# Four joined changes to a graph network kernel: first loads, early exponentials, rows moved to ScalarE, fewer VectorE instructions

## What was changed

The start: ACT loads only the weights, biases and node features of node stage 0 first (6 loads on a semaphore of their own), the other 42 loads after that stage's third group and after the zeroing of `spread_wide`; the digits of the source indices and the one-hot marks of the first 20 groups are made before node stage 0, and ACT issues the stores of its tables. The last node stages: the differences for the exponentials of a group are made in the group before, the factor 1/sum is multiplied into the two exponentials and no longer into the features, ReLU moves into ACT's copy out of PSUM (stage 4) or into the addition (stage 5), and ACT applies the last normalisation. The sorted pass: ACT forms the messages of the last 3 of 14 rows in 12 instructions. Fewer DVE instructions: the 14 one-row compares of a sorting group are two wide operations on bf16 rows, its held rows move behind the ranks and the places, and in the edge passes the copy of the chain flags is left out while ACT writes the kept maximum, the carried maximum and the chain costs. The diff, cut to its core (`M0` is 20, `low_rows` is stored in bf16):

```diff
+        lows = [hot(msg, s * ntile // 2, P) for s in range(2)]
...
-            sp.wait_ge(zero_tile, 5)
-            chunks(ew, "edge_weight", ew_in)
-
-
             sp.wait_ge(zeros_ready, 1)
             wide = spread_wide.rearrange("(p c) d -> p c d", c=CH)
             for g in range(NG):
                 sp.dma_start(wide[:, g * B:(g + 1) * B, :].rearrange("p b d -> p (b d)"), zeros).then_inc(zeroed, 16)
+            sp.wait_ge(zero_tile, 5)
+            chunks(ew, "edge_weight", ew_in)
...
+            load_first(WA[0][:, 0:D], a["L0_gnn_W1"])
+            load_first(WA[0][:, D:2 * D], a["L0_gnn_W4"])
+            load_bias(load_first, "L0_gnn_b1")
+            load_bias(load_first, "L0_gnn_b4")
+            load_first(X[:, 0:NB - 1, :], a["x"][0:(NB - 1) * P, :].rearrange("(b p) d -> p b d", p=P))
+            load_first(X[0:ROWS, NB - 1, :], a["x"][(NB - 1) * P:N, :])
+
+            def load_rest():
+
+                for name in BIAS:
+                    if name not in ("L0_gnn_b1", "L0_gnn_b4"):
+                        load_bias(load, name)
...
+            def save_first_tables(g):
+
+                act.wait_ge(n_stage, g + 1)
+                act.dma_start(table[0].rearrange("(b p) w -> p b w", p=P)[:, grp(g), :],
+                              stage[:, 0:KB * GW[0]].rearrange("p (b w) -> p b w", b=KB)).then_inc(tab_saved, 16)
+                act.dma_start(dst_table[0].rearrange("(b p) w -> p b w", p=P)[:, grp(g), :],
+                              zslot(0, g)[:, 0:KB * ZW[0]].rearrange("p (b w) -> p b w", b=KB)).then_inc(dtab_saved, 16)
...
+                def scale_tail(g):
+
+                    act.wait_ge(weighed, g + 1)
+                    for j in range(AR, B):
+                        for h in range(4):
+                            w = h * (B + 1) + j + 1
+                            m = act.activation(psA[:, msg_at[j] + 33 * h:msg_at[j] + 33 * (h + 1)], srows[g % 3][:, j + 1, 33 * h:33 * (h + 1)],
+                                               ACT.Copy, scale=exqs[g % 2][:, w:w + 1])
+                    m.then_inc(tail_scaled, 1)
+
                 exponentials(0)
                 for g in range(NG):
+                    scale_tail(g)
...
+                def exponentials(g):
+
+                    act.wait_ge(exp_asked, KG * (ph - 4) + g + 1)
+                    act.activation(small[:, 4 - 2 * (g % 2), 0:56], small[:, 3 - 3 * (g % 2), 0:56], ACT.Exp).then_inc(exp_done, 1)
...
+                def normed(g):
+
+                    act.wait_ge(n_norm, KG * 5 + g + 1)
+                    for b in range(KB):
+                        m = act.activation(X[:, g * KB + b, :], mixed[g % 2][:, b, :], ACT.Identity, scale=small[:, 10, b:b + 1], bias=small[:, 9, b:b + 1])
+                    m.then_inc(n_stage, 1)
...
-                        call(small[:, 4, 0:56], small[:, 3, 0:56], ACT.Exp)
+                    if ph == 4:
+                        turned(ACT.Relu)
+                        if g < KG - 1:
+                            exponentials(g + 1)
...
+                    if ph == 0 and g:
+                        save_first_tables(g - 1)
+                    if ph == 0 and g == ZS - 1:
+                        act.wait_ge(zeroed, 16 * NG)
+                        load_rest()
...
+                            act.wait_ge(sums_saved[s], it * 16 + (16 + 16 * IT * TURN[ph]))
+                            mx3, sc3, nf3 = (t[:, 0:n].rearrange("p (h b) -> p h b", h=H) for t in (mx, sc, nf))
+                            S3 = sums[:, s * B * W:(s + 1) * B * W].rearrange("p (b w) -> p b w", b=B)
+                            m = act.activation(S3[:, :, F:F + H].rearrange("p b h -> p h b"), mx3[:, :, 1:B + 1], ACT.Copy)
+                            if g < NG - 1:
+                                act.activation(sc3[:, :, 0], mx3[:, :, B], ACT.Copy)
+                                m = act.activation(nf3[:, :, 1:B + 1], cont[:, (g + 1) * B:(g + 2) * B].unsqueeze(1).to_broadcast([P, H, B]),
+                                                   ACT.Copy, scale=BIG, bias=-BIG)
+                            m.then_inc(next_ready, 1)
...
-            def build(holds, g):
+            def build(g):
 
                 s, ce = g % 2, slice(g * B, (g + 1) * B)
-                link(cp(lowg[:, :], lowb[:, ce]))
+                if g % 7 == 0:
+                    note(cp(lowg, lowb[:, g * B:(g + 7) * B]))
                 tt(hotL[s], lowb[:, ce].unsqueeze(1).to_broadcast([P, P, B]), numbers, ALU.is_equal)
                 tt(hotH[s], highb[:, ce].unsqueeze(1).to_broadcast([P, NB, B]), numbers[:, 0:NB, :], ALU.is_equal)
                 dve.wait_ge(low_landed[s], 16 * (g // 2 + 1))
                 tt(hotT[s], lows[s], nodep.unsqueeze(2).to_broadcast([P, B, P]), ALU.is_equal)
-                if g:
-                    dve.wait_ge(held_copied, g)
-                    dve.wait_ge(dst_landed[s], 16 + 16 * IT + 16 * (g // 2))
-                for j in range(B):
-                    m = stt(same[s][:, j, :], lows[s][:, j, :], lowg[:, j:j + 1], earlier, ALU.is_equal, ALU.mult)
-                    if g:
-                        hold_row(holds, g, j)
-                m.then_inc(built, 1)
+                dve.wait_ge(dve_step, st.value())
+                link(tt(same[s], lows[s], lowg[:, g % 7 * B:(g % 7 + 1) * B].unsqueeze(2).to_broadcast([P, B, P]), ALU.is_equal))
+                tt(same[s], same[s], earlier.unsqueeze(1).to_broadcast([P, B, P]), ALU.mult).then_inc(built, 1)
...
+                held_next = g < NG - 1
                 dve.wait_ge(ranks_done, g + 1)
-                for lo, hi, at in RANKS:
+                for k, (lo, hi, at) in enumerate(RANKS):
                     m = tt(picked[:, lo:hi, :], psA[:, at:at + (hi - lo) * NB].rearrange("p (b w) -> p b w", w=NB),
                            hotH[s][:, :, lo:hi].rearrange("p w b -> p b w"), ALU.mult)
-                link(m)
-                link(red(spot[:, :], picked))
+                    if k == 0 and held_next:
+                        hold_row(holds, g + 1, 0)
+                note(m)
+                if held_next:
+                    hold_row(holds, g + 1, 1)
+                dve.wait_ge(dve_step, st.value())
+                note(red(spot[:, :], picked))
+                if held_next:
+                    hold_row(holds, g + 1, 2)
+                dve.wait_ge(dve_step, st.value())
                 if g >= 2:
                     dve.wait_ge(sort_out[s], 16 * B * (g // 2))
                 cp(place[:, s, :], spot[:, :]).then_inc(place_ready, 1)
+                if held_next:
+                    for j in range(3, B):
+                        hold_row(holds, g + 1, j)
...
+            source_digits()
+            for g in range(M0):
+                s, ce = g % 2, slice(g * B, (g + 1) * B)
+                if g >= 2:
+                    dve.wait_ge(hist_used, g - 1)
+                tt(dhotL[s], lowb[:, ce].unsqueeze(1).to_broadcast([P, P, B]), numbers, ALU.is_equal)
+                tt(dhotH[s], highb[:, ce].unsqueeze(1).to_broadcast([P, NB, B]), numbers[:, 0:NB, :], ALU.is_equal).then_inc(hist_ready, 1)
+            dve.wait_ge(hist_used, M0)
+            dve.wait_ge(loaded_first, 16 * FIRST_LOADS)
...
-                    tt(msgp[:, 0:B * F].rearrange("p (b h d) -> p b h d", b=B, h=H), h4(srows[g % 3][:, 1:B + 1, 0:F], H),
-                       eq[:, :, 1:B + 1].rearrange("p h b -> p b h").unsqueeze(3).to_broadcast([P, B, H, d1]), ALU.mult).then_inc(sorted_used, 1)
+                    tt(msgp[:, 0:AR * F].rearrange("p (b h d) -> p b h d", b=AR, h=H), h4(srows[g % 3][:, 1:AR + 1, 0:F], H),
+                       eq[:, :, 1:AR + 1].rearrange("p h b -> p b h").unsqueeze(3).to_broadcast([P, AR, H, d1]), ALU.mult).then_inc(sorted_used, 1)
...
+                def ask_exponentials(g):
+
+                    dve.wait_ge(nrow_in[g % NS], nrow_at(ph, g))
+                    mR = nrows[g % NS][:, 0:KB * SW[ph - 1]].rearrange("p (b w) -> p b w", b=KB)[:, :, F:F + 4]
+                    own = aux[:, grp(g), D:D + 4]
+                    asked = small[:, 3 - 3 * (g % 2), 0:56]
+                    link(tt(sm(5, 4), mR, own, ALU.max))
+                    tt(asked[:, 0:28].rearrange("p (b h) -> p b h", h=4), mR, sm(5, 4), ALU.subtract)
+                    tt(asked[:, 28:56].rearrange("p (b h) -> p b h", h=4), own, sm(5, 4), ALU.subtract).then_inc(exp_asked, 1)
...
-                        mR = R[:, :, F:F + 4]
-                        own = aux[:, grp(g), D:D + 4]
-                        e1 = small[:, 4, 0:28].rearrange("p (b h) -> p b h", h=4)
-                        e2 = small[:, 4, 28:56].rearrange("p (b h) -> p b h", h=4)
-                        link(tt(sm(5, 4), mR, own, ALU.max))
-                        link(tt(small[:, 3, 0:28].rearrange("p (b h) -> p b h", h=4), mR, sm(5, 4), ALU.subtract))
-                        ask(tt(small[:, 3, 28:56].rearrange("p (b h) -> p b h", h=4), own, sm(5, 4), ALU.subtract))
```

(108 more changed lines are left out.)

161 lines of the change are left out of this document (101 added, 60 removed).

## The computation

```python
# layer 0, gated sum over the edges of a node
theta = x[dst] - x[src]
w = sigmoid(relu(theta @ W1 + b1) @ W2 + b2)
out = segment_sum(w * theta, dst) + indeg * (x @ W4 + b4)
# layer 1, attention of 4 heads over edges grouped by src (row = src, col = dst)
val_exp = exp(val - segment_max(val, row)[row]) * edge_val
agg = segment_sum(val_exp * h_neigh[col], row) / segment_sum(val_exp, row)
# layer 2, attention of 8 heads over edges grouped by dst, then a feed-forward block
# layer 3, two attention layers of 4 heads over edges grouped by dst, each node its own neighbour too
e = exp(e - m[dst]); out = segment_sum(e * h[src], dst) / segment_sum(e, dst) + b
```

## The kernel as it stood

| what | value |
|---|---|
| time, median of 3 runs (lowest to highest) | 7957.04 us (7937.19 to 7993.11) |
| the profiled execution's own time | 7987.04 us |
| its span in the trace | 7985.3 us, 38138 instructions |
| DVE busy | 4857.6 us (61%), 12287 instructions |
| POOL busy | 4266.9 us (53%), 4445 instructions |
| PE busy | 1286.4 us (16%) |
| ACT busy | 796.5 us (10%), 2200 instructions |
| granted TensorE clock, mean | 0.53 |
| moved by DMA | 1058.93 MB, 133 GB/s |

### One profiled run, no edit

One profiled execution on the slowest core, in us unless ns is written; L12 is line 12 of the kernel. 1 busy time (PEld: TensorE's weight loads), 2 busy tenths in 40 slices (PEclk: granted clock), 3 DMA queues, 4 the chain that ended last, 5 costly groups with the idle time before them and its releaser, 6 DMA issues. The chain is left out here.

```text
span 7985.3 us, 38138 instructions
## 1 busy us (share of the span) xinstructions
PE 1286.4 (16%) x8049; PEld 1113.8 (14%) x8049; DVE 4857.6 (61%) x12287; ACT 796.5 (10%) x2200; POOL 4266.9 (53%) x4445
## 2 busy tenths in 40 slices
PE   5100000133333333333000000171000002000000
PEld 4100000133333333332000000051000001000000
DVE  5676777675665554997677777644444445444446
ACT  0121222210000000111000000061000000000001
POOL 1665666545554544004555555525666667666664
PEclk9555555555555555555555555585555555555555
DMA  8554555332332322773455555302333332333332
GB/s 337 164 167 159 178 174 167 102 105 104 119 109 102 112 103 83 282 279 122 156 166 170 172 174 171 121 16 72 99 97 97 98 100 62 99 96 100 99 99 73
DMA packets 338952, 1058.93 MB, mean 133 GB/s; under 512 B 99541, under 2 KB 163137, under 8 KB 331294
## 3 DMA queue, kind: packets, MB, share of 16 engines
q0 software_dynamic: 166752, 401.68, 18.3%
q1 hardware_dynamic: 123362, 375.40, 12.9%
q10 hardware_dynamic: 48604, 279.41, 9.5%
HBM read 628.66 MB, written 427.59 MB: 132 GB/s over the span
## 5 line engine op out<-in xcount | busy, mean ns | idle before, releaser
L655 POOL DMA_INDIRECT rows<-table,idx x3136 | 2984.9, 952 | 1718.4 <-issue 963.3
L1164 DVE SCALAR_TENSOR_TENSOR sums<-sums,cg,psA 128x132 f32<-128x132 f32 (+2 forms) x3462 | 1207.0, 349 | 632.5 <-DVE sums L1164 281.5
L581 POOL DMA_INDIRECT by_src<-ebuf,place x784 | 753.1, 961 | 754.2 <-DVE place L1161 469.8
L1164 DVE SCALAR_TENSOR_TENSOR psA<-psA,cg,dstf 128x128 f32<-128x128 f32 x1566 | 556.3, 355 | 317.2 <-remote 219.4
L872 PE MATMUL psA<-dstf,ones 128*128 128x512 f32 x10 | 9.5, 1072 | 3575.9 <-DVE dstf L2004 3575.9
L743 PE MATMUL psA<-attr,sums 128*128 128x49 f32 x1568 | 406.0, 404 | 739.7 <-DVE attr L1344 738.3
L743 PEld LDWEIGHTS psA<-attr,sums 128*128 128x128 f32 x1568 | 397.0, 326 | 750.5 <-DVE attr L1344 749.6
L872 PEld LDWEIGHTS psA<-dstf,ones 128*128 128x128 f32 x10 | 2.7, 315 | 3577.5 <-DVE sums L1164 2274.4
L1153 DVE TENSOR_TENSOR psA<-rows,psA 128x1848 f32<-128x1848 f32 (+1 forms) x224 | 469.7, 2097 | 6.4 <-DVE dstf L1164 0.5
L1111 ACT ACTIVATE psA<-df 128x60 f32<-128x60 f32 (+1 forms) x168 | 40.4, 241 | 2880.4 <-DVE df L1153 2136.2
L1161 DVE TENSOR_SCALAR sc<-mx 128x4 f32<-128x4 f32 (+1 forms) x224 | 43.8, 196 | 462.4 <-DMA rows<-table,idx 379.9
(11 more groups left out here) (322 smaller groups left out, 5180.0 us busy)
## 6 DMA issues: line engine op xcount, KB each, us to landing
dstf<-spread_wide SPq DMA_DIRECT2D x168, 924.0 KB
states<-sums ACTq DMA_DIRECT2D x150, 952.0 KB, 3.8
rows<-by_src SPq DMA_DIRECT2D x55, 1035.0 KB, 5.4
states<-sums ACTq DMA_DIRECT2D x56, 1008.0 KB
spread_wide<-sums SPq DMA_DIRECT2D x56, 924.0 KB, 24.8
states<-sums ACTq DMA_DIRECT2D x56, 903.0 KB
rows<-table,idx POOLq DMA_INDIRECT x3136
msg<-low_rows SPq DMA_DIRECT2D x28, 896.0 KB
```

The lines of the kernel that those rows point to most:

```text
L581: pool.indirect_dma_start(by_src[:, :], bass.IndirectOffsetOnAxis(ap=place[:, s, j:j + 1], axis=0), payload[:, s, j, :], None).then_inc(so ...
L655: pool.indirect_dma_start(rows[:, at:at + GW[ph]], None, table[ph][:, :], bass.IndirectOffsetOnAxis(ap=idx[:, s, j:j + 1], axis=0)).then_i ...
L1164: return dve.scalar_tensor_tensor(o_, a_, s_, b_, op0, op1)
```

## Measured

Faster: a run takes 3.1% less time than it did.

| | before | after |
|---|---|---|
| time, median (lowest to highest) | 7964.43 us (7886.79 to 7993.11) | 7706.27 us (7698.39 to 7727.94) |
| runs | 10 | 10 |
| profiled execution, own time / span | 7987.04 / 7985.3 us | 7687.66 / 7685.9 us |

The ratio of the times is 0.9692, interval 0.9664 to 0.972: the kernel is 3.1% faster, 258 us by the medians. The two profiled executions differ by 299 us, more than the medians, so parts read from that pair add up to somewhat too much.

What follows compares the result with a forecast made beforehand. The prediction took time as spread over stages with different limits and summed by stage: 80 + 40 + 25 + 15 + 25 + 5 = 190 us off 7957. Not trusting the first two fully, it forecast 7785 us, range 7690 to 7890.

Steps and rivals of the forecast that it cites:

- faster by over 1%: Whole kernel: outcome given a chance of 0.83, against 0.14 for within 1% and 0.03 for slower by over 1%.
- sum of 190 us: Whole kernel: 80 + 40 + 25 + 15 + 25 + 5 us off 7957, the first two not trusted in full.
- Sorting stage, 80 us forecast: Sorting stage: a fifth of POOL's 411.9 us wait for the places goes, estimate 80 us.
- if stalls follow the count: Sorting stage: stalls tied to DVE's instruction stream shrink with some 13 of about 56 DVE instructions gone a group.
- Edge passes, 40 us forecast: Four edge passes: POOL waits less for the next indices (228.0 us in the first pass), estimate 40 us.
- neither cause named: Edge passes: four small DVE instructions a group less, and 20 groups of source marks moved to the start; together 40 us.
- Sorted pass, 25 us forecast: Sorted pass: 3 of 14 message rows go from DVE to ACT, 0.45 us times 56 groups, 25 us.
- Start, 15 us forecast as gain: Start: 35 us of work fills DVE's 53.10 us idle gap, but scatters still wait for the zeroing; 15 us.
- strongest way to the other side: Held rows following the places and ACT's late loads delaying the fourth node group cost 150 us; kernel ends at 8010.
- Last node stage, 25 us forecast: Last node stage: work leaves DVE's 13.8 us group, 4 us times 7 is 28 us, held by gathers to 25.
- The stage before it: 5 us forecast: Node stage before the last, which gathers and scatters on POOL: a gain of 5 us.

## Afterwards

### Why the prediction was right, and where its steps were not

Main cause: in the sorting stage, in which DVE works out the places of a group's edges and POOL then scatters them with 14 transfers, the change moves the 14 rows that DVE holds for the next group. They stood between the compares, ahead of the ranks and places; now 3 stand in pauses of the work on the ranks and 11 behind the places. With only this order changed back and forth, and the 14 narrow compares in both, the stage took 1459.4 us and 1330.9 us in one execution each, 128.5 us, where three executions of equal sorting code differ by 37 us, and the kernel 7814.49 and 7656.16 us (medians of four). The whole change gained some 250 us (0.9692 of the time before, interval 0.9664 to 0.972). Before, places and next scan followed each other in 0.48 us, POOL mostly ran two batches on end, TensorE's sums reached DVE only behind the second one (in 25 of 27 cases), and then POOL waited some 20 us for the next places, about every second group. After, the scan starts 4.85 us behind the places and POOL pauses 1.6 to 7.8 us between most batches: mostly groups of 20 to 24 us instead of 18 and 35 to 38 in turn.

The forecast of 7785 us, 7690 to 7890, held the measured 7706.27 us, 16 us above its lower end, and faster by over 1% was its likeliest outcome. Its sum of 190 us fell short of the measured 258 us. The waits of the sorting stage were rightly named as the largest gain, but for the wrong reason, and no cause was found for what the edge passes gained; that the time still fell into the range is in part luck and its width.

- **Sorting stage, 80 us forecast, 160 us measured in the profiled pair, 139 us with the stage's old work put back.** The step that failed is the one from fewer DVE instructions to fewer stalls ("if stalls follow the count"). With as few instructions as in the changed kernel but the held rows ahead of the ranks, 91 us of the stage were lost again (1412.3 against 1320.8 us) and DVE stood 27 times before its first copy; with all 14 narrow compares and the new order the stage took 1330.9 us, with 6 such stands. The forecast also took a group for about 56 DVE instructions; the trace has about 38 of them before and 25 after. The profile before held the better reading: in 25 of 27 groups whose sums TensorE formed while POOL issued transfers, TensorE's word on them (its update of the semaphore for which DVE waits) came 1.7 to 4.3 us behind POOL's row of transfers. With POOL's transfers doubled the longest stand of DVE grew from 25.8 to 54.2 us, at unchanged DVE work. What the count is worth isn't shown: 47 us in the old order and 10 us in the new one, where three executions of equal sorting code differ by 37 us.
- **Edge passes, 40 us forecast; the passes were 109 us shorter in the profiled pair, but neither cause named was found to carry it.** With the small instructions put back on DVE the time was 0.9696 of before, against 0.9692. With only 2 groups of marks made at the start it was 0.9612, no slower. Neither part paid by itself; both put back together was not tried. What shortened these passes, by 67 us or more in all seven profiled executions behind the change, stays open; a single pass of equal code differs by 39 to 62 us from one execution to another.
- **Sorted pass, 25 us forecast, 20 us measured.** Right mechanism; the messages fell by 0.40 us a group, not 0.45, and ACT's 12 instructions of 2.63 us in all hid behind DVE.
- **Start, 15 us forecast as gain, 8 us lost.** The gap of 53.10 us was filled and the first scatter came at 157.4 instead of 174.0 us. But the first gather came at 258.2 instead of 249.8 us. ACT issues 42 late loads from 169 to 202 us, during which it copies no transposes, and the fourth node group waited 29.75 us; the forecast had named this very thing, on its strongest way to the other side, and left it out of its sum. The marks made ahead cost as well: with 2 groups of them instead of 20 and the same late loads (a wait of 28.48 us) the first gather came at 250.0 us.
- **Last node stage, 25 us forecast, 18 us measured** (18 to 24 over the runs). Four of six steps from group to group took 9.4 to 9.7 us instead of some 13.8, the other two 12.8 and 14.9. The last group's end hardly shrank (17.1 to 16.9 us). The stage before it: 5 us forecast, none measured.
- **The other side.** It feared that held rows no longer hide between compares when they follow the places. The opposite held: between the compares they stood on the path from TensorE's word to the places, while behind the places POOL is at work, and only the next scan waits for them. It was the move which paid most.

### What to carry to other kernels

In a loop where one engine (here POOL) consumes what another makes, put what the consumer waits for first, and all work that belongs to a later turn right behind it: the same instructions in another order were worth 128 us in the stage, while what 12 instructions fewer a group were worth in the new order (10 us) is lost in the spread of 37 us. When idle times alternate, short and long every second turn, lay their ends beside the other engines' timelines before putting a price on instructions. An end that mostly comes just behind another engine's batch points to that engine; look for ends that don't before calling it the rule. And an engine asked to issue dozens of loads does nothing else for that time: place such a block where none of its copies is awaited.

### What the hardware showed unexpectedly

**TensorE's word is late while POOL issues indirect transfers.** The trace records when the semaphore of the prefix sums was updated. In the sorting stage of the kernel before, this was at most 1.7 us behind the start of the last matmul (median 0.24 us) in the 29 groups in which POOL issued no transfer then, and 3.1 to 26.9 us behind it (median 25.6 us) in the 27 in which POOL did. With the transfers doubled the median of such groups was 62.3 us and DVE stood up to 54.2 us, for the same matmuls. So it is TensorE's update that is late, and not DVE that is slow to see it: in one stand of 22.56 us in the kernel before the last matmul started at 2069.28, the update came at 2094.98 and DVE's copy at 2095.43 us. Whether the matmuls themselves ended late isn't shown, since ends on PE are modelled. Nor is the end of POOL's row the rule: in the kernel before 25 of the 27 late words came behind it, but with the wide compares and the held rows ahead of the ranks 13 of 19 recorded ones came in the middle of it, and so did most words on the ranks in the kernel before (just ahead of that stand DVE took up the ranks at 2070.32 us, while POOL was issuing transfers, 6.4 us behind the last of their matmuls).

**Instructions in steps of 0.70 us.** In edge passes DVE fell now and then into starts 1.40 us apart; here a stretch of the kernel before, and below it the same two instructions at their usual pace:

```profile
4500.95 0.35 DVE L1164 SCALAR_TENSOR_TENSOR sums<-sums,cg,psA 128x136 f32<-128x136 f32 x1 [1.04 <-remote]
...
4502.35 0.36 DVE L1164 SCALAR_TENSOR_TENSOR psA<-psA,cg,dstf 128x128 f32<-128x128 f32 x1 [1.05 <-remote]
...
4521.10 0.34 DVE L1164 SCALAR_TENSOR_TENSOR sums<-sums,cg,psA 128x136 f32<-128x136 f32 x1
4521.37 0.35 DVE L1164 SCALAR_TENSOR_TENSOR psA<-psA,cg,dstf 128x128 f32<-128x128 f32 x1
```

1.40 us instead of 0.27 us, at unchanged length of each. In edge passes 0 and 2 such stretches came back after 110 to 130 recorded DVE instructions, while POOL gathered. That looks like the supply of instructions, but it was only seen, not tried. The number of instruction packets says nothing on it (queue 14: 171 to 172), since all engines together have as many instructions as before (38138 and 38330). Their times don't settle it either: no packet of queue 14 started in the stretch shown, the nearest ones at 4485.5 and 4551.6 us. The Trainium skill, "Runtime: NRT & Kernel Launch", section "Instruction fetch mechanics", says that an engine's instructions are refilled in blocks of 256 over its own DMA queue and that crossing a block is mostly hidden. The trace agrees with blocks of 16 KB on queue 8 (63 packets, 1.03 MB) and not on queue 14 (172 packets, 1.41 MB, 8 KB each); if the slow stretches are refills, they were not hidden here.

**The spread of a stage.** The changed kernel repeats within about 0.4% from run to run, while an edge pass of unchanged code differs by up to 62 us (5%) between executions. Stage by stage differences under that say little; for those only the times of several runs, or the count of stands, decide.
